# Transposing ten of sixteen groups of rows with the DMA crossbar in place of TensorE and ScalarE

## The chip, the cores and the metric

The kernel runs on the eight cores of one Trainium2 chip. Each core works on its own two sequences of the batch of sixteen, with no traffic between cores. The metric is the device time of the slowest core in microseconds (us). Each core has TensorE (PE in the rows, its weight loads PEld), VectorE (DVE), ScalarE (ACT), GpSimd (POOL) and SyncE (SP), and 16 DMA engines that all queues share.

## The reference

```python
x = L0_attn_X                                    # (16, 4096, 1024) float32
xn = _layernorm(x, axis=-1)
Q = xn @ Wq + bq;  K = xn @ Wk + bk;  V = xn @ Wv + bv
S_ = jnp.tril(jnp.einsum('bqd,bkd->bqk', Q, K)) / jnp.sqrt(1024)
A = jax.nn.softmax(S_, axis=2)
out = jnp.einsum('bqk,bql->bql', A, V)           # A is summed over k and V over its rows, apart
h = gelu(einsum('bsd,fd->bsf', xn, _ternary(W1)) + b1)      # 4096 wide
ffn = einsum('bsf,df->bsd', h, _ternary(W2)) + b2
x = x + out + ffn
```

In `'bqk,bql->bql'` the index k stands in A alone, so the attention output is V times the sum of a row of the softmax. The kernel still computes every score, since it computes that sum from them.

## The kernel before, in words

Each core has 8192 rows of x, in sixteen **groups** of 512 rows (n or m = 0 to 15; eight to a sequence, `G = 8`), and each group in four tiles of 128 rows (q = 4n + i). The work has a prologue (weights loaded, the product of Wq and Wk), an **attention phase** up to about 768 us, and then two long phases of feed-forward products that read the normalized rows back from DRAM. The change touches the attention phase alone.

In the attention phase a group goes through these steps:

- `load_x` (SyncE's queue, L455): four loads of 512 KB into slots of x. Up to q = 23 there are eight slots; from q = 24 there are four, so the load of tile q waits for the normalization of tile q - 4.
- `stats` (VectorE, L661 to L667), `rstds` (ScalarE, L1025 and L1027), `norm` (VectorE, L677): the normalized tile is written in bf16 to `xnb`, which holds four tiles. VectorE then takes a dot product of each (`dot`, L683).
- `transpose` (TensorE, L1198): eight 128x128 transposes of a tile into a bank of PSUM; `evac_t` (ScalarE, L1059) copies the bank to `xnt`, which holds eight groups.
- `keep` (SyncE's queue, L460): a store of 1 MB of `xnt` to DRAM, for the later phases.
- `query` (TensorE, L1218): eight results of eight matmuls from the transposed group, copied out by ScalarE (L1046).
- `score` (TensorE, L1231): 4g + 4 results for the group's place g in its sequence, of eight matmuls each, the last four on the diagonal and narrower. VectorE takes the row maximum of each (`term`, L693) and ScalarE the exponential (L1036); only then is its bank free.

One list, `takers`, sets the order on TensorE, VectorE and ScalarE: s(n) are the scores of group n and q(n) its queries, and the list runs q(0), q(1), s(0), q(2), s(1), q(3), ..., s(5), q(7), s(6), s(7), q(8), q(9), s(8), q(10), ..., s(13), q(15), s(14), s(15). Each result takes the next of a ring of six banks, and TensorE waits for the bank that was used six results earlier. The tables `stats_at`, `norm_at`, `trans_at` and `dot_at` hang the other steps on results: group m's stats and norm on q(m-1) (for m = 9 on results 4 to 15 of s(7)), its transposes on the first four results of s(m-2) (for m = 8 and 9 on results 4 to 7 and 18 to 21 of s(7)). GpSimd loads the feed-forward weights in the same time, for ScalarE's sum of magnitudes (L1042) and VectorE's ternary conversion (L699, L702), both hung on results too.

SyncE's queue is one list in program order: `keep(n + 2)`, then `load_x(n + 4)`, each with its waits. An entry that waits holds up all behind it.

Of the kernel before, what the change touches and what calls it, by code (L numbers as in the profile page):

```python
# [42 lines left out]
def build_program(nc, B, SEQ):  # L43
    NG = B * G
    NT = 4 * NG
# [94 lines left out]
    xnb = r2[:, 4096:6144].bitcast(BF16)  # L140
# [58 lines left out]
    pe_t = sem("pe_t")  # L199
# [4 lines left out]
    pe_s = sem("pe_s")  # L204
# [9 lines left out]
    a_wq = sem("a_wq")  # L214
    a_xt = sem("a_xt")
# [15 lines left out]
    v_xn = sem("v_xn")  # L231
    v_wk = sem("v_wk")
# [27 lines left out]
    def tb(n):  # L260
        b, g = divmod(n, G)
        return b * 4 * 36 + 2 * g * (g + 1)
# [48 lines left out]
                norm_at["q", m - 1, (4, 5, 6, 7)[i]] = 4 * m + i  # L311


    trans_at, dot_at = {}, {}
    for m in range(2, NG):
        for i in range(4):
            if m == G:
                trans_at.setdefault((G - 1, 4 + i), []).append(4 * m + i)
                dot_at[G - 2, 2 * i] = 4 * m + i
            elif m == G + 1:  # L320
                trans_at.setdefault((G - 1, 18 + i), []).append(4 * m + i)
                dot_at[G - 1, 20 + 2 * i] = 4 * m + i
            elif m % G == 2:

                trans_at.setdefault((m - 2, (0, 1, 1, 2)[i]), []).append(4 * m + i)
                dot_at[m - 2, i] = 4 * m + i
            else:
                trans_at.setdefault((m - 2, i), []).append(4 * m + i)
                dot_at[m - 2, 2 * i] = 4 * m + i


# [117 lines left out]
    def sync_prog(sp):  # L449
        def load_x(n):  # L450
            for q in range(4 * n, 4 * n + 4):
                if q >= 8:

                    sp.wait_ge(v_xn, q - 8 + 1 if q < 28 else q - 4 + 1)
                sp.dma_start(x_tile(q), x_rows(q)).then_inc(d_x[x_slot(q)], 16)  # L455

        def keep(n):

            sp.wait_ge(a_xt, 4 * n + 4)
            sp.dma_start(xs_h.ap()[n * 128:(n + 1) * 128, :], xnt[:, (n % G) * 4096:(n % G + 1) * 4096]).then_inc(d_xs, 16)  # L460

        for o in range(8):
            sp.dma_start(wqf[:, o * 1024:o * 1024 + 512], wqt_h.ap()[o * 128:(o + 1) * 128, 0:512]).then_inc(d_wq[o], 16)
# [10 lines left out]
        keep(0)  # L474
        keep(1)
        load_x(3)
        for n in range(NG):
            if n + 2 < NG:
                keep(n + 2)
            if n == G - 1:  # L480
                sp.wait_ge(v_fin, 1)
                sp.dma_start(nm, nmi_h.ap()).then_inc(d_ini[0], 16)
                sp.dma_start(zc, zi_h.ap()).then_inc(d_ini[1], 16)
            if n + 4 < NG:
                load_x(n + 4)

        sp.wait_ge(v_rt, 1)
        for b in range(4):
# [1 line left out]
                         rrt[32 * b:32 * b + 32, :].rearrange("i (c j) -> i c j", c=2)).then_inc(d_rs, 16)  # L490

        sp.wait_ge(d_w2d, 16 * NFT)
        sp.wait_ge(pe_t, NT)
        sp.wait_ge(v_dot, NT)
        sp.wait_ge(v_w, 64)
        sp.wait_ge(pe_s, tb(NG))
# [6 lines left out]
        for i in range(NG):  # L503
            for v in range(4):
# [7 lines left out]
                if i < NG - 1:  # L512
# [4 lines left out]
                    c = 4 * i + v  # L517
# [33 lines left out]
        for k in range(NT):  # L551
            q = row_tile(k)
# [22 lines left out]
    def pool_prog(gp):  # L575
        def load_abs(k):
            if k >= 6:
                gp.wait_ge(a_abs, k - 5)
            s = 2 + k % 6
            gp.dma_start(absb[:, s * 1024:(s + 1) * 1024], w_src(k)).then_inc(d_abs[k % 6], 16)  # L580

        def load_tern(k):
            if k >= 3:
                gp.wait_ge(v_w, k - 2)
            gp.dma_start(stg[:, (k % 3) * 1024:(k % 3 + 1) * 1024], w_src(k)).then_inc(d_stg[k % 3], 16)

        for dst, src in ((bql[:], bq_h.ap()), (bkl[:], bk_h.ap())):
            gp.dma_start(dst, src).then_inc(d_b, 16)
        for dst, src in ((ident[:], id_h.ap()), (b1l[:], b1_h.ap()), (maskneg, mask_h.ap())):
            gp.dma_start(dst, src).then_inc(d_c, 16)  # L590

        gp.wait_ge(v_wk, 16)
        gp.wait_ge(d_x[3], 16)
        for k in range(6):
            load_abs(k)
        for kind, n, k in takers:
            if (kind, n, k) == ("s", 5, 0):

                gp.wait_ge(v_xn, 24)
                for i in range(3):  # L600
                    load_tern(i)
            for i in abs_at.get((kind, n, k), []):
                if i + 6 < 64:
                    load_abs(i + 6)
            for i in tern_at.get((kind, n, k), []):
                if i + 3 < 64:
                    load_tern(i + 3)
                if i >= 32:

                    gp.wait_ge(v_w, i + 1)  # L610
                    gp.dma_start(w2d_h.ap()[(i - 32) * 128:(i - 31) * 128, :], w_dst(i)).then_inc(d_w2d, 16)
        gp.wait_ge(v_w, 64)
        gp.wait_ge(pe_t, NT)
        gp.wait_ge(v_dot, NT)

        gp.wait_ge(v_df, 8)
        gp.wait_ge(v_fin, 2)

        def load_wv(j):
            gp.dma_start(wvt[j], wv_h.ap()[j * 128:(j + 1) * 128, :]).then_inc(d_wv, 16)  # L620

        for j in range(6):
            load_wv(j)


        w2_sums = ((w2sum(0), w2q(0, 1), w2q(0, 0), ALU.subtract), (w2sum(1), w2q(1, 1), w2sum(0), ALU.subtract),
                   (w2q(0, 1), w2q(1, 1), w2q(0, 1), ALU.subtract), (w2sum(2), w2q(1, 0), w2sum(1), ALU.subtract))
        for i in range(2, NG):
            gp.wait_ge(d_xr[i % 2], 16 * (i // 2))
            for n, (out, a, b) in enumerate(xn_sums(i)):  # L630
                if i > 2 or n > 0:
                    gp.wait_ge(p_xs, 4 * (i - 2) + n)
                gp.tensor_tensor(out, a, b, ALU.subtract).then_inc(p_xs, 1)  # L633
            if i - 2 < 4:
# [12 lines left out]
        gp.wait_ge(d_bb, 32)
        gp.wait_ge(v_hx, 4)
        for k in range(2, NT):
            gp.wait_ge(d_xo[k % 4], 16 * (k // 4 + 1))  # L650
            gp.tensor_tensor(xo[k % 4], xo[k % 4], b2b, ALU.add).then_inc(p_add, 1)  # L651


    def vector_prog(v):
# [15 lines left out]
        def norm(q):  # L670
            i = q % 4
            v.wait_ge(a_rs, q // 4 + 1)
            if q >= 4:

                v.wait_ge(pe_t, q - 3)
                v.wait_ge(v_dot, q - 3)
            v.tensor_scalar(xnb[:, i * 1024:(i + 1) * 1024], x_tile(q), mv[:, 2 * i:2 * i + 1], rstd[:, i:i + 1],  # L677
                            ALU.subtract, ALU.mult).then_inc(v_xn, 1)
# [338 lines left out]
    def scalar_prog(a):  # L1017
# [31 lines left out]
        def evac_t(q):  # L1049
            n, i = divmod(q, 4)  # L1050
            if n >= G:

                a.wait_ge(d_xs, 16 * (n - G + 1))
            elif n == 2:

                a.wait_ge(v_wk, 16)
            slot = xnt[:, (n % G) * 4096:(n % G + 1) * 4096].rearrange("p (j c) -> p j c", j=NJ)
            a.wait_ge(pe_t, q + 1)
            a.activation(slot[:, :, i * 128:(i + 1) * 128], bank16(4 + q % 2).rearrange("p (j c) -> p j c", j=NJ), AF.Copy  # L1059
                         ).then_inc(a_xt, 1)  # L1060

# [58 lines left out]
        for m in range(NFT):  # L1120
            f = m // 2 + 16 * (m % 2)
# [70 lines left out]
    def tensor_prog(t):  # L1192
        def transpose(q):
            t.wait_ge(v_xn, q + 1)
            if q >= 2:
                t.wait_ge(a_xt, q - 1)
            for j in range(NJ):
                k = t.transpose(bank16(4 + q % 2)[:, j * 128:(j + 1) * 128],  # L1198
                                xnb[:, q % 4 * 1024 + j * 128:q % 4 * 1024 + (j + 1) * 128], ident[:])
            k.then_inc(pe_t, 1)  # L1200
# [11 lines left out]
        def query(n, e):  # L1212
            slot = (n % G) * 4096
            b = bank(ring("q", n, e))
            t.wait_ge(a_xt, 4 * n + 4)
            bank_free("q", n, e)
            for j in range(NJ):
                k = t.matmul(b, aw[:, j * 1024 + e * 128:j * 1024 + (e + 1) * 128],  # L1218
                             xnt[:, slot + j * 512:slot + (j + 1) * 512], start=j == 0, stop=j == NJ - 1)
            k.then_inc(pe_q, 1)  # L1220
# [328 lines left out]
```

## Time and profile before

| | |
|---|---|
| three timed runs | 2551.25, 2785.03, 3048.09 us |
| profiled execution | 2541.58 us |
| its span (slowest core; cores 2535.0 to 2540.0) | 2540.0 us |
| TensorE busy | 2506.2 us, 99% of the span |
| VectorE, ScalarE, GpSimd busy | 62%, 38%, 17% |
| share of the chain that ended last on PE | 98% |
| granted TensorE clock of the cores | 0.998 to 1.000 |

The profile counts a matmul from its start to its modelled end, and these overlap, so a busy TensorE is not TensorE at its peak; the distance from one start to the next is what a matmul costs. Starts are in microseconds from the start of the span. The stage of a row is found by its line: a run of L1218 is a q(n), and the runs of L1231 after it are an s(n).

### The profile page before, as it was taken

The page shows a single profiled execution, that of the slowest core. Times are in us where ns is not written, and L with a number is a line of the kernel's source. Part 1 is how long each engine was busy: PE and PEld are TensorE (multiplying, and loading weights), DVE is VectorE, ACT ScalarE, POOL GpSimd, SP SyncE. Part 2 cuts the span into 40 slices and gives each one's busy share as a digit, 9 for nine tenths or more (in the row PEclk, how much of TensorE's full clock was granted, in tenths as well). Part 3 has the DMA queues.
Part 4 walks back from the last instruction along what each step waited for, and adds up shares of the span by engine and source line. Part 5 has one row for each costly group of instructions (what it writes and reads, how often), then busy time and mean ns, then how long its engine had stood idle before and what let it go on. Part 6 is the DMA issues. An engine that isn't in the chain of part 4 may idle for free.

```text
span 2540.0 us, 43942 instructions; the slowest of 8 cores (2535.0 to 2540.0 us)
## 1 busy us (share of the span) xinstructions
PE 2506.2 (99%) x15513; PEld 1492.0 (59%) x15595; DVE 1569.0 (62%) x2428; ACT 957.1 (38%) x2173; POOL 427.5 (17%) x327
## 2 busy tenths in 40 slices
PE   7999999999999999999999999999999999999999
PEld 3544444554444888888888887444444444444444
DVE  4655786678677555555555556766665666666663
ACT  3677666555444556555565554000000000000000
POOL 0011110001120455121121110111111111111110
PEclk9999999999999999999999999999999999999999
DMA  9566764443343422322232233355555554554453
GB/s 261 191 202 207 226 202 146 147 128 124 107 127 121 142 100 101 118 116 101 101 117 108 109 108 105 116 154 154 158 171 173 169 170 156 162 153 154 153 154 101
DMA packets 104374, 369.32 MB, mean 145 GB/s; under 512 B 11440, under 2 KB 27840, under 8 KB 90592
## 3 DMA queue, kind: packets, MB, share of 16 engines
q1 hardware_dynamic: 64448, 227.99, 26.3%
q0 software_dynamic: 21280, 73.50, 10.1%
q10 hardware_dynamic: 18432, 65.02, 8.4%
q8 instruction: 129, 2.11, 0.4%
q14 instruction: 85, 0.70, 0.1%
HBM read 251.09 MB, written 117.47 MB: 145 GB/s over the span
## 4 chain that ended last, share of the span: by engine, by line
PE 98%; DMA 1%; DVE 1%; issue 0%; ACTq 0%; ACT 0%; DVEq 0%
PE ps L1421 30%; PE ps L1340 29%; PE ps L1231 18%; PE ps L1218 9%; PE ps L1429 7%; PE ps L1330 2%; PE ps L1198 1%; PE ps L1240 1%; DMA w2s<-wkt 1%; PE ps L1393 0%; ACTq L1064 0%; PE ps L1235 0%; PE ps L1247 0%; DVE r L875 0%; ACT xnt L1059 0%
## 5 line engine op out<-in xcount | busy, mean ns | idle before, releaser
L1340 PE MATMUL ps<-xnt,w1s 128*128 128x256 bf16 (+1 forms) x3840 | 478.2, 273 | 0.1
L1231 PE MATMUL ps<-xnt,r 128*128 128x512 bf16 (+3 forms) x2252 | 466.0, 361 | 2.3
L836 DVE COPY ps<-ps 128x512 f32<-128x512 f32 x360 | 251.8, 700 | 339.2 <-PE ps L1340 335.1
L1151 ACT ACTIVATE r<-ps,b1l 128x256 f16<-128x256 f32 x944 | 369.1, 479 | 208.5 <-DVE ps L840 208.5
L1340 PEld LDWEIGHTS ps<-xnt,w1s 128*128 128x128 fp8e4 x3840 | 375.7, 98 | 44.0 <-issue 0.3
L1169 ACT ACTIVATE ps<-ps 128x512 f32<-128x512 f32 x96 | 55.9, 582 | 905.3 <-PE ps L1429 841.8
L1340 PE MATMUL ps<-xnt,w2s 128*128 128x256 f16 (+1 forms) x2880 | 373.2, 273 | 1.0 <-DVE ps L836 1.0
L1231 PEld LDWEIGHTS ps<-xnt,r 128*128 128x128 bf16 x2304 | 216.9, 98 | 221.9
L1340 PEld LDWEIGHTS ps<-xnt,w2s 128*128 128x128 fp8e4 x2880 | 281.7, 98 | 33.8 <-issue 1.2
L693 DVE TENSOR_REDUCE r<-ps 128x1 f32<-128x512 f32 (+3 forms) x288 | 183.7, 644 | 167.4 <-PE ps L1231 163.9
L1036 ACT ACTIVATE ps<-ps,r 128x512 f32<-128x512 f32 (+3 forms) x288 | 179.9, 625 | 156.2 <-DVE r L693 155.5
L1218 PE MATMUL ps<-xnt,r 128*128 128x512 bf16 x1002 | 223.8, 381 | 2.9 <-ACT xnt L1059 1.5
L633 POOL TENSOR_TENSOR xnt<-xnt 128x1024 f16<-128x1024 bf16 x56 | 118.8, 2121 | 466.9 <-DMA xnt<-xs 460.9
L1218 PEld LDWEIGHTS ps<-xnt,r 128*128 128x128 bf16 x1024 | 100.3, 98 | 122.1 <-issue 3.9
L840 DVE TENSOR_TENSOR ps<-ps,r 128x512 f32<-128x512 f32 x240 | 154.6, 690 | 0.0
L651 POOL TENSOR_TENSOR r<-r 128x1024 f32<-128x1024 f32 x32 | 77.7, 2430 | 441.0 <-DMA r<-x 373.0
L651 POOL TENSOR_TENSOR w2s<-w2s,r 128x1024 f32<-128x1024 f32 x30 | 72.8, 2425 | 388.9 <-DMA w2s<-x 388.9
L1046 ACT ACTIVATE r<-ps,csb 128x512 bf16<-128x512 f32 x128 | 87.4, 686 | 98.9 <-PE ps L1218 98.7
L1421 PE MATMUL ps<-r,xnt 128*128 128x512 fp8e4 x528 | 119.5, 379 | 0.0
L1421 PE MATMUL ps<-r 128*128 128x512 fp8e4 x528 | 119.5, 379 | 0.0
L1421 PE MATMUL ps<-xnt 128*128 128x512 fp8e4 x520 | 117.8, 379 | 0.0
L1421 PE MATMUL ps<-xnt,w2s 128*128 128x512 fp8e4 x512 | 115.7, 379 | 0.0
(151 smaller groups left out, 2771.2 us busy)
## 6 DMA issues: line engine op xcount, KB each, us to landing
hs<-r SPq DMA_DIRECT2D x60, 1024.0 KB, 4.2
r<-x SPq DMA_DIRECT2D x93, 512.0 KB, 5.7
xnt<-xs SPq DMA_DIRECT2D x30, 1024.0 KB, 6.3
w1s<-hs ACTq DMA_DIRECT2D x60, 512.0 KB, 9.2
r<-hs ACTq DMA_DIRECT2D x60, 512.0 KB, 8.0
w2s<-x SPq DMA_DIRECT2D x35, 512.0 KB, 5.0
w2s<-w1t POOLq DMA_DIRECT2D x32, 512.0 KB, 6.9
xs<-xnt SPq DMA_DIRECT2D x16, 1024.0 KB, 4.6
```

The source lines that it names most:

```text
L633: gp.tensor_tensor(out, a, b, ALU.subtract).then_inc(p_xs, 1)
L651: gp.tensor_tensor(xo[k % 4], xo[k % 4], b2b, ALU.add).then_inc(p_add, 1)
L693: v.reduce_max(nm[:, col:col + 1], bank(ring("s", n, k), w), axis=AX.X, negate=True).then_inc(v_mx, 1)
L836: v.tensor_copy(bank(fbank(R, dst)), bank(fbank(R, src))).then_inc(v_k, 1)
L840: v.tensor_tensor(b, b, esb[:, R % 2 * 512:(R % 2 + 1) * 512], ALU.add).then_inc(v_c, 1)
L1036: a.activation(src, src, AF.Exp, bias=nm[:, col:col + 1], accum_out=zc[:, col:col + 1]).then_inc(a_e, 1)
L1151: a.activation(h6(hc(i, u // 2))[:, :, g, t % 4, h], w, AF.Gelu, bias=b1l[:, t + 16 * g:t + 16 * g + 1]).then_inc(a_g, 1)
L1218: k = t.matmul(b, aw[:, j * 1024 + e * 128:j * 1024 + (e + 1) * 128], xnt[:, slot + j * 512:slot + (j + 1) * 512], start=j == 0, stop=j == ...
L1231: m = t.matmul(b, qt[:, o:o + 128], xnt[:, c * 4096 + j * 512:c * 4096 + j * 512 + w], start=j == 0, stop=j == NJ - 1)
L1340: k = t.matmul(bank(fbank(R, which))[:, q * 256:(q + 1) * 256], w[:, j, f * 128:(f + 1) * 128], x[:, j, :], start=fresh and q == 0 and j = ...
L1421: k = t.matmul(out, a(f), b[:, f, :], start=fresh and f == 0, stop=f == 15 and P < 2, skip_group_check=True)
L1429: k = t.matmul(out, va(j), vb(j), start=False, stop=j == 3, skip_group_check=True)
```

## The change

Groups 5 to 9 and 11 to 15 are transposed by DMA; groups 0 to 4 and 10 stay with TensorE and ScalarE (`by_pe`). SyncE's queue gets four transposes (`dma_start_transpose`, one for a tile of 128 x 1024 bf16, 256 KB) for each of the ten groups, which read `xnb` and write `xnt`. Every reader of the old semaphores waits for the new ones `d_t` instead: the norm of the next group, `keep`, the queries of the group. The order of SyncE's queue changes: for a group by DMA it is transposes of m, load of x of m + 1, `keep(m)`; for group 10 it is `keep(10)`, then the load of x of 11. From group 8 on, the transposes of a group also wait until the scores of group 7 that read its slot of `xnt` are done.

```diff
+    def by_pe(n):
+        return n < 5 or n == G + 2
+
+    tiles_pe = [q for q in range(NT) if by_pe(q // 4)]
+    turned = {q: i + 1 for i, q in enumerate(tiles_pe)}
+
+    def crossed(n):
+        return sum(not by_pe(g) for g in range(n + 1))
...
         def keep(n):
 
-            sp.wait_ge(a_xt, 4 * n + 4)
+            if by_pe(n):
+                sp.wait_ge(a_xt, turned[4 * n + 3])
+            else:
+                for i in range(4):
+                    sp.wait_ge(d_t[i], 16 * crossed(n))
             sp.dma_start(xs_h.ap()[n * 128:(n + 1) * 128, :], xnt[:, (n % G) * 4096:(n % G + 1) * 4096]).then_inc(d_xs, 16)
+
+        def transpose(q):
+
+            n, i = divmod(q, 4)
+            sp.wait_ge(v_xn, q + 1)
+            if crossed(n) == 1 and i == 0:
+
+                sp.wait_ge(v_wk, 16)
+                sp.wait_ge(a_wq, 16)
+            if n >= G and i == 0:
+
+                sp.wait_ge(d_xs, 16 * (n - G + 1))
+                sp.wait_ge(pe_s, tb(G - 1) + 4 * (n - G + 1))
+            slot = xnt[:, (n % G) * 4096:(n % G + 1) * 4096].rearrange("p (j c) -> p j c", j=NJ)
+            sp.dma_start_transpose(slot[:, :, i * 128:(i + 1) * 128], xnb[:, i * 1024:(i + 1) * 1024]).then_inc(d_t[i], 16)
...
-        for n in range(NG):
-            if n + 2 < NG:
-                keep(n + 2)
-            if n == G - 1:
+        for m in range(2, NG):
+            if m == G + 2:
                 sp.wait_ge(v_fin, 1)
...
-            if n + 4 < NG:
-                load_x(n + 4)
+            if by_pe(m):
+                keep(m)
+            else:
+                for i in range(4):
+                    transpose(4 * m + i)
+            if m + 2 < 7:
+                load_x(m + 2)
+            elif 7 <= m + 1 < NG:
+                load_x(m + 1)
+            if not by_pe(m):
+                keep(m)
...
-                v.wait_ge(pe_t, q - 3)
+                if by_pe(q // 4 - 1):
+                    v.wait_ge(pe_t, turned[q - 4])
+                else:
+                    v.wait_ge(d_t[i], 16 * crossed(q // 4 - 1))
...
         def query(n, e):
             slot = (n % G) * 4096
             b = bank(ring("q", n, e))
-            t.wait_ge(a_xt, 4 * n + 4)
+            if by_pe(n):
+                t.wait_ge(a_xt, turned[4 * n + 3])
+            else:
+                for i in range(4):
+                    t.wait_ge(d_t[i], 16 * crossed(n))
```

The first place is SyncE's queue from the load of x of group 8 to that of group 10. `xs` is the DRAM copy, `r` holds the slots of x and `xnb`; `v_xn` counts normalized tiles, `a_xt` transposed ones, `pe_s` scores. Before:

```order
L455 DMA r<-x 128x1024 [waits v_xn] x4
L460 DMA xs<-xnt 128x4096 [waits a_xt]
L455 DMA r<-x 128x1024 [waits v_xn] x4
L460 DMA xs<-xnt 128x4096 [waits a_xt]
L455 DMA r<-x 128x1024 [waits v_xn] x4
```

The same stretch now:

```order
L488 DMA_TRANSPOSE xnt<-r 128x8x128 [waits v_xn] x4
L464 DMA r<-x 128x1024 [waits v_xn] x4
L473 DMA xs<-xnt 128x4096 [waits d_t0,d_t1,d_t2,d_t3]
L488 DMA_TRANSPOSE xnt<-r 128x8x128 [waits v_xn,d_xs,pe_s]
L488 DMA_TRANSPOSE xnt<-r 128x8x128 [waits v_xn] x3
L464 DMA r<-x 128x1024 [waits v_xn] x4
L473 DMA xs<-xnt 128x4096 [waits d_t0,d_t1,d_t2,d_t3]
L488 DMA_TRANSPOSE xnt<-r 128x8x128 [waits v_xn,d_xs,pe_s]
L488 DMA_TRANSPOSE xnt<-r 128x8x128 [waits v_xn] x3
L464 DMA r<-x 128x1024 [waits v_xn] x4
```

The loads of x of group 9 (the second `L464` row) stood behind the normalization of group 8; they now stand behind group 8's four transposes as well, the first of which waits for `pe_s`, the fourth score of s(7).

The second place is TensorE at q(10) and s(9), up to the diagonal. Before:

```order
L1218 MATMUL ps<-xnt,r 128x512 x64
L1231 MATMUL ps<-xnt,r 128x512 x8
L1198 MATMUL ps<-ident_sb,r 128x128 x8
L1231 MATMUL ps<-xnt,r 128x512 x8
L1198 MATMUL ps<-ident_sb,r 128x128 x8
L1231 MATMUL ps<-xnt,r 128x512 x8
L1198 MATMUL ps<-ident_sb,r 128x128 x8
L1231 MATMUL ps<-xnt,r 128x512 x8
L1198 MATMUL ps<-ident_sb,r 128x128 x8
L1231 MATMUL ps<-xnt,r 128x128
```

The same now:

```order
L1262 MATMUL ps<-xnt,r 128x512 x64
L1275 MATMUL ps<-xnt,r 128x512 x32
L1275 MATMUL ps<-xnt,r 128x128
L1279 MATMUL ps<-r,ident_sb 128x128
L1275 MATMUL ps<-xnt,r 128x128 x7
```

The four blocks of eight transposes are gone, and the four scores stand back to back. Each of the eight results of q(11) now waits for four `d_t` and its bank, where it waited for `a_xt` and its bank.

## Rows read from the trace of the kernel before

**Rows 1.** The page: busy time of TensorE, and the chain that ended last.

```profile
PE 2506.2 (99%) x15513; PEld 1492.0 (59%) x15595; DVE 1569.0 (62%) x2428; ACT 957.1 (38%) x2173; POOL 427.5 (17%) x327
PE 98%; DMA 1%; DVE 1%; issue 0%; ACTq 0%; ACT 0%; DVEq 0%
```

**Rows 2.** Waits of TensorE: who waited <- for whom: total us, times, longest.

```profile
PE ps L1240 <- DVE w1s L757: 15.7, 4, 11.6
PE ps L1330 <- ACT r L1125: 2.9, 1, 2.9
```

**Rows 3.** Groups of instructions: count | busy us, mean ns of one | idle before.

```profile
L1198 PE MATMUL ps<-ident_sb,r 128*128 128x128 bf16 x512 | 38.6, 219 | 1.2 <-ACT xnt L1059 1.2
L693 DVE TENSOR_REDUCE r<-ps 128x1 f32<-128x512 f32 (+3 forms) x288 | 183.7, 644 | 167.4 <-PE ps L1231 163.9
L1036 ACT ACTIVATE ps<-ps,r 128x512 f32<-128x512 f32 (+3 forms) x288 | 179.9, 625 | 156.2 <-DVE r L693 155.5
```

**Rows 4.** TensorE's timeline, start of s(5): start, us from first start to last end.

```profile
212.70 1.89 PE L1231 MATMUL ps<-xnt,r 128*128 128x512 bf16 x8
214.42 0.61 PE L1198 MATMUL ps<-ident_sb,r 128*128 128x128 bf16 x8
214.87 1.89 PE L1231 MATMUL ps<-xnt,r 128*128 128x512 bf16 x8
...
221.39 20.94 PE L1231 MATMUL ps<-xnt,r 128*128 128x512 bf16 x95
...
242.22 0.66 PE L1231 MATMUL ps<-xnt,r 128*128 128x128 bf16 x8
```

**Rows 5.** SyncE's queue in order of time: the issues of L455 and L460.

```profile
311.87 2.50 SPq L455 DMA_DIRECT2D r<-x  x4
378.74 0.33 SPq L460 DMA_DIRECT2D xs<-xnt  x1
...
441.16 2.50 SPq L455 DMA_DIRECT2D r<-x  x4
451.57 0.33 SPq L460 DMA_DIRECT2D xs<-xnt  x1
```

**Rows 6.** TensorE's timeline in s(7), at the first transposes of group 8.

```profile
359.83 10.31 PE L1231 MATMUL ps<-xnt,r 128*128 128x512 bf16 x46
369.98 0.61 PE L1198 MATMUL ps<-ident_sb,r 128*128 128x128 bf16 x8
```

**Rows 7.** VectorE's timeline: the first stats of group 9.

```profile
370.25 0.69 DVE L693 TENSOR_REDUCE r<-ps 128x1 f32<-128x512 f32 x1 [1.03 <-PE ps L1231]
370.85 1.27 DVE L661 BATCH_NORM_STATS2 bst<-r 128x6 f32<-128x512 f32 x2
```

**Rows 8.** The loads of x: all of L455, then those of 387 to 394 us.

```profile
L455 SPq DMA_DIRECT2D r<-x x61: 327/328/1407, 28.7 to 566.5; - x61
...
DMA to landing us min/median/max: 3.9/6.7/7.3
```

**Rows 9.** DMA issues: KB each, median us from issue to landing.

```profile
xnt<-wqt SPq DMA_DIRECT2D x16, 256.0 KB, 12.2
```

**Rows 10.** VectorE's timeline: the norms of groups 5, 11, 12 and 13.

```profile
166.48 2.26 DVE L677 TENSOR_SCALAR r<-r,mv,rstd 128x1024 bf16<-128x1024 f32 x3 [1.97 <-ACT rstd L1027]
460.56 2.98 DVE L677 TENSOR_SCALAR r<-r,mv,rstd 128x1024 bf16<-128x1024 f32 x4 [0.89 <-ACT rstd L1027]
487.57 2.98 DVE L677 TENSOR_SCALAR r<-r,mv,rstd 128x1024 bf16<-128x1024 f32 x4 [1.97 <-ACT rstd L1027]
521.55 2.98 DVE L677 TENSOR_SCALAR r<-r,mv,rstd 128x1024 bf16<-128x1024 f32 x4 [1.97 <-ACT rstd L1027]
```

**Rows 11.** TensorE's timeline: the starts of q(5), q(11), q(12) and q(13).

```profile
198.88 1.46 PE L1218 MATMUL ps<-xnt,r 128*128 128x512 bf16 x6
...
479.08 13.98 PE L1218 MATMUL ps<-xnt,r 128*128 128x512 bf16 x63
...
513.28 13.76 PE L1218 MATMUL ps<-xnt,r 128*128 128x512 bf16 x62
...
553.95 6.42 PE L1218 MATMUL ps<-xnt,r 128*128 128x512 bf16 x29
```

**Rows 12.** Busy time by stretch (247 to 302 us): PE, PEld, DVE, ACT, POOL, clock, DMA share, GB/s.

```profile
246.70:301.50 54.80, 54.51 (x290) 26.95 (x294) 43.38 (x68) 34.32 (x76) 8.83 (x17) 1.00 0.74 225
```

**Rows 13.** The chain that ended last, its longest piece, in the feed-forward phase.

```profile
830.31 732.01 PE ps L1340 x6704
```

More of the change, by code:

```diff
@@ L184, in build_program @@
     d_xs = sem("d_xs")
+    d_t = [sem(f"d_t{i}") for i in range(4)]
     d_ini = [sem("d_ini0"), sem("d_ini1")]
@@ L311, in build_program @@
                 norm_at["q", m - 1, (4, 5, 6, 7)[i]] = 4 * m + i
+    def by_pe(n):
[4 more added lines that the diff above has]
+        return sum(not by_pe(g) for g in range(n + 1))
     trans_at, dot_at = {}, {}
     for m in range(2, NG):
+        if by_pe(m):
+            for i in range(4):
+                trans_at.setdefault((m - 2, (0, 1, 1, 2)[i] if m % G == 2 else i), []).append(4 * m + i)
         for i in range(4):
             if m == G:
-                trans_at.setdefault((G - 1, 4 + i), []).append(4 * m + i)
                 dot_at[G - 2, 2 * i] = 4 * m + i
             elif m == G + 1:
-                trans_at.setdefault((G - 1, 18 + i), []).append(4 * m + i)
                 dot_at[G - 1, 20 + 2 * i] = 4 * m + i
             elif m % G == 2:
-                trans_at.setdefault((m - 2, (0, 1, 1, 2)[i]), []).append(4 * m + i)
                 dot_at[m - 2, i] = 4 * m + i
             else:
-                trans_at.setdefault((m - 2, i), []).append(4 * m + i)
                 dot_at[m - 2, 2 * i] = 4 * m + i
@@ L483, in sync_prog @@
                 sp.dma_start(zc, zi_h.ap()).then_inc(d_ini[1], 16)
-            if n + 4 < NG:
-                load_x(n + 4)
+            if by_pe(m):
+                keep(m)
[8 more added lines that the diff above has]
+                keep(m)
         sp.wait_ge(v_rt, 1)
@@ L492, in sync_prog @@
         sp.wait_ge(d_w2d, 16 * NFT)
-        sp.wait_ge(pe_t, NT)
+        sp.wait_ge(pe_t, len(tiles_pe))
         sp.wait_ge(v_dot, NT)
@@ L612, in pool_prog @@
         gp.wait_ge(v_w, 64)
-        gp.wait_ge(pe_t, NT)
+        gp.wait_ge(pe_t, len(tiles_pe))
+        for i in range(4):
+            gp.wait_ge(d_t[i], 16 * crossed(NG - 1))
         gp.wait_ge(v_dot, NT)
@@ L1057, in evac_t @@
             slot = xnt[:, (n % G) * 4096:(n % G + 1) * 4096].rearrange("p (j c) -> p j c", j=NJ)
-            a.wait_ge(pe_t, q + 1)
+            a.wait_ge(pe_t, turned[q])
             a.activation(slot[:, :, i * 128:(i + 1) * 128], bank16(4 + q % 2).rearrange("p (j c) -> p j c", j=NJ), AF.Copy
@@ L1194, in transpose @@
             t.wait_ge(v_xn, q + 1)
-            if q >= 2:
-                t.wait_ge(a_xt, q - 1)
+            if turned[q] > 2:
+                t.wait_ge(a_xt, turned[q] - 2)
             for j in range(NJ):
@@ L1214, in query @@
             b = bank(ring("q", n, e))
-            t.wait_ge(a_xt, 4 * n + 4)
+            if by_pe(n):
+                t.wait_ge(a_xt, turned[4 * n + 3])
+            else:
+                for i in range(4):
+                    t.wait_ge(d_t[i], 16 * crossed(n))
             bank_free("q", n, e)
@@ L1323, in tensor_prog @@
         t.wait_ge(v_w, 32)
-        t.wait_ge(a_xt, NT)
         for m in range(NFT):
```

## The prediction, made before the changed kernel was run

> **What bounds the kernel.** I read the page first: TensorE is busy 99% of the span, and the chain that ended last is 98% TensorE [rows 1]. Its waits come next, since a gap is what a change can take or add: the longest is 15.7 us in the prologue and the next 2.9 us in the feed-forward phase [rows 2]. Neither is in the attention phase up to 768 us, where the ten groups lie. So TensorE's instructions set the time there, what is taken off TensorE is gained in full, and any wait the change puts in front of TensorE is paid in full. ScalarE's copies (L1059) are off the path and their removal is worth nothing by itself. Whether the gain holds in the later phases: they are a chain of TensorE too, so an earlier start moves them whole.
>
> **What leaves TensorE.** I take the cost of a tile's transposes from starts, not from busy time. In s(5) a score without transposes is (242.22 - 221.39) / 12 = 1.736 us (twelve results of eight; one of the 96 matmul records is missing), and one with a block of eight transposes behind it is 214.87 - 212.70 = 2.17 us [rows 4]. A block costs 0.434 us, and forty blocks 17.4 us, all on the path. As an upper bound, busy time gives 38.6 x 320 / 512 = 24.1 us [rows 3].
>
> **What comes to SyncE's queue.** Forty transposes. The trace has none, so two numbers are unknown: h, the time from one transpose to when the queue can take its next entry (its pace), and how long the last one takes to land. For h the low end is a plain issue, 0.33 us, and the high end the median landing of a load of the same 256 KB, 12.2 us, measured among the crowd of weight loads of the prologue [rows 8, 9]. The longest hold of a plain issue is 1.41 us [rows 8]. I take h = 1.4 us, my choice and no measurement: I assume that a transposed tile is more work to issue than a plain one, which puts it nearest to the longest hold of a plain one, and 12.2 us belongs to 24 loads issued in a row. For landing I take 5.5 us, between the 3.9 and 6.7 us of loads twice its size [rows 8].
>
> **Where the transposes' time is hidden.** A group by DMA is normalized in q(m-1) and needed at q(m), with all of s(m-2) between. The shortest such window is group 11's (s(9) has only eight results). The times below are the profile's own, with what the removed blocks before them take off where it matters.
>
> *Place A, x of group 9.* Its load was issued at 311.87 us, straight after group 8's norms [rows 5]. Now it stands behind transposes of group 8 that wait for the fourth score of s(7). The transposes of TensorE at 369.98 stand behind the fifth score [rows 6], so the fourth ends near 369.98 - 1.74 = 368.3. The load's first tile lands at 368.3 + 4h + 0.3 + 6.7 [rows 8]. VectorE wants that tile right after the row maximum of the fifth score, at 370.85 [rows 7], so it stands still, and behind it stand the maxima of the sixth score and all later ones. TensorE can go on for six banks: the twelfth score would start at 369.98 + 6 x 1.736 = 380.4, and needs the bank of the sixth. That is free at landing + 1.3 (stats) + 0.64 (maximum) + 0.63 (exponential) [rows 3, 7], 2.6 us. The stall is 368.3 + 4h + 7.0 + 2.6 - 380.4 = 4h - 2.5 us: 3.1 us at h = 1.4, none at h = 0.33. It happens once; afterwards VectorE has work of 2.7 us for each pair of results of 3.5 us and catches up.
>
> *Place B, group 11.* The load of x of 11 was issued at 441.16, and now stands behind `keep(10)`, at 451.57 [rows 5]. Its last tile lands near 461.5 (0.3 us, four issues in 2.5 us, 7.3 us to land), its norms begin near 464.5 instead of 460.56 [rows 10] and the first is done at 465.5. q(11) would start at 479.08 [rows 11] less four blocks, 477.3. The last of four transposes is issued at 465.5 + 3h and has landed 5.5 us later: the stall is 3h - 6.3 us, so none up to h = 2.1, and none at 1.4. ScalarE, which waits in q(10) for group 11's variances, is held some 4 us longer than before, within its six banks.
>
> *Other groups.* Group 5 has 198.88 - 167.3 = 31.6 us, group 12 23.2 us and group 13 29.9 us [rows 10, 11] (norms begin 0.8 us before the first tile is done, and 1.7 us is taken off for the removed blocks of 12 and 13). At h = 1.4 a group needs 4.2 + 5.5 = 9.7 us. Cost: nothing. The cover is the scores between, and it is gone when a tile takes over six microseconds.
>
> *Waits on TensorE.* Each of 80 query results now waits for four semaphores instead of one, all long reached. In the feed-forward phase a weight load and its matmul pass in 732.01 / 6704 = 0.109 us [rows 13], so an instruction can be taken in 0.055 us, and the 0.217 us of a pair here leaves room for two more. I cost it at nothing; with three more waits and no room at all it would be 80 x 0.16 = 13 us, and that is the bound.
>
> **The sum.** -17.4 (blocks) + 3.1 (place A) + 0 (place B) + 0 (waits) = -14.3 us. Against the profiled execution's own 2541.58 us (span 2540.0) that is 2527.3 us. The three timed runs spread over 500 us, so their median, 2785.03, says nothing on a change of this size; the lowest, 2551.25, is 9.7 us above the profiled one, and the range allows for that.
>
> **A rule beside it.** The sum holds h at 1.4 us on no direct row. The Trainium skill (Advanced Engine Details and Errata, X-Bar Transpose) has crossbar transposes run at 350 to 400 GB/s; as an estimate from that page, 256 KB take 0.7 us, place A costs nearly nothing and the sum would be -17 us. No row here shows a transpose, so neither is tested yet.
>
> **Rivals.**
> 1. *The gain is given back at places A and B* (h of 2.5 to 8 us). For it: the transposes share 16 DMA engines that are already busy 0.74 at 225 GB/s in 247 to 302 us [rows 12]. Against: around place A only the magnitude loads run. At h = 4: A 13.5, B 5.7, sum +1.8, 2543 us. At h = 5: 17.5 + 8.7 - 17.4 = +8.8, 2550 us. The gain is used up at 4h - 2.5 + 3h - 6.3 = 17.4, h = 3.7.
> 2. *The crossbar is slow, and q(m) waits for it group after group* (slower). If a tile takes the 12.2 us of rows 9 and they go one by one, a group takes 48.8 us. Group 5 is late by 17.2, place A costs 46.3, place B 465.5 + 48.8 - 477.3 = 37.0, group 12 25.6 and group 13 18.9: 145 us, less 17.4 is +128, 2669 us or more, with the other groups left out. It is slower by 2% (+51 us) from h = 8.3 us, where these five give 1.6, 30.7, 21.4, 10.0 and 3.3. Against it: rows 9 is a crowded queue, where 256 KB loads waited for each other. The Trainium skill speaks for it: VectorE: DVE Perf Modes, The three transpose paths, times a 128x128 block at 1309 ns by the crossbar against 390 ns by TensorE, and advises TensorE where PSUM will do; an estimate from that page is eight blocks of 1.3 us in a row, 10.5 us a tile, and about +93 us. The trace has TensorE's own block at 0.434 / 8 = 0.054 us in the stream [rows 4], far under the page's 390 ns, so its figures are single operations with their latency and I give them little weight as a pace.
> 3. *Contention*: the transposes of groups 6, 7 and 8 push the weight loads of GpSimd back, and ScalarE and VectorE wait for these. Twelve tiles of 256 KB at 225 GB/s are 14 us [rows 12]; all of it on the path gives -14.3 + 14 = 0, 2541 us. Against: loads are six and three deep.
>
> **Chances and range.** Forecast 0.58, rival 1 0.24, rival 2 0.09, rival 3 0.07, something else 0.02. The low end is 2518 us, the upper bound of the gain (24.1 us). The high end takes in rival 1 at h = 5 (2550) and the 9.7 us between executions: 2561. A change within 2% (51 us) is about what a measurement of this kernel can't tell from none. Forecast, rivals 1 and 3 are all within it: 0.90; slower 0.09; faster by 2% would need three times all that the blocks can give: 0.01.
>
> **What would show each step.** L1198's row should fall from 512 matmuls to 192 and TensorE's busy time by about 15 us. The issue rows of the transposes give h directly, as the distance of one to the next in a group whose norms are done. Place A shows as a wait of TensorE's L1275 for ScalarE and of VectorE's stats for the load of x, once, near 375 us. Place B shows as a wait of L1262 for DMA; I expect none, at q(11) or elsewhere. I am wrong if a tile paces at over 2 us, if L1262 waits at several groups, or if the queries' results lie more than 1.74 us apart without a wait.

## The result: a third of the forecast gain

The change takes 2547.15 us (median of 20 runs, 2539.98 to 3045.15) where the kernel before takes 2550.51 (20 runs as well). In some executions of either kernel the cores of one half of the chip run at a lower clock throughout, which is why the times reach 3045 us; the ratio leaves these out. It is 0.9983, with a 95% interval of 0.9976 to 0.9990. That is some 4 us gained, where 14.3 had been forecast.

The profiled execution of the change took 2546.65 us. Its page, busy times and the chain of work that ended last, by engine (before in [rows 1]):

```profile
PE 2505.0 (98%) x15275; PEld 1476.6 (58%) x15275; DVE 1554.1 (61%) x2428; ACT 920.9 (36%) x2133; POOL 427.9 (17%) x327
...
PE 96%; SPq 1%; DMA 1%; DVE 1%; issue 0%; ACT 0%; DVEq 0%; ACTq 0%
```

The chain was 98% TensorE and is 96%, and SyncE's queue (SPq) is in it for the first time. Next the groups of instructions on TensorE (line, operation, count | busy us, mean ns | idle before, and what ended it):

```profile
L1275 PE MATMUL ps<-xnt,r 128*128 128x512 bf16 (+3 forms) x2304 | 473.7, 366 | 9.5 <-ACT ps L1076 9.5
...
L1238 PE MATMUL ps<-ident_sb,r 128*128 128x128 bf16 x192 | 14.2, 219 | 1.2 <-ACT xnt L1099 1.2
```

The transposes have gone from 512 matmuls to 192, as in [rows 3], but the scores (L1275, which was L1231) now have 9.5 us of idle time ahead of them. The list of waits says that this is one wait (who waited <- for whom: total us, times, longest). Every core has it once, each with its own length. Core 6, then core 0, then core 3:

```profile
PE ps L1275 <- ACT ps L1076: 9.5, 1, 9.5
```

```profile
PE ps L1275 <- ACT ps L1076: 10.2, 1, 10.2
```

```profile
PE ps L1275 <- ACT ps L1076: 4.2, 1, 4.2
```

I then followed core 6, the slowest, back from that wait. The timeline of SyncE's queue on it (start, us, instruction), at groups 5, 6, 8, 9 and 11:

```profile
168.56 8.01 SPq L488 DMA_TRANSPOSE xnt<-r  x4
...
207.61 5.39 SPq L488 DMA_TRANSPOSE xnt<-r  x4
213.09 2.69 SPq L464 DMA_DIRECT2D r<-x  x4
...
370.01 12.18 SPq L488 DMA_TRANSPOSE xnt<-r  x4
382.29 3.24 SPq L464 DMA_DIRECT2D r<-x  x4
...
400.02 9.16 SPq L488 DMA_TRANSPOSE xnt<-r  x4
...
479.80 5.39 SPq L488 DMA_TRANSPOSE xnt<-r  x4
```

Four transposes hold the queue for 5.4 us at most groups, for 7 to 9 us at groups 5, 9 and 13, where nothing behind them is needed soon, and for 12.2 us at group 8. Only then do the loads of x of group 9 go out. Each instruction's hold of the queue (min/median/max in ns) and the time to landing, at group 6 and then at group 8:

```profile
L488 SPq DMA_TRANSPOSE xnt<-r x4: 1243/1282/1303, 207.6 to 211.7; - x4
...
DMA to landing us min/median/max: 3.3/4.0/8.9
```

```profile
L488 SPq DMA_TRANSPOSE xnt<-r x4: 1262/2712/5217, 370.0 to 380.9; - x4
...
DMA to landing us min/median/max: 3.1/8.0/11.1
```

What follows on the other engines, core 6 (in brackets the idle time before, and what ended it):

```profile
388.66 1.28 DVE L698 BATCH_NORM_STATS2 bst<-r 128x6 f32<-128x512 f32 x2 [16.21 <-DMA r<-x]
389.86 1.27 DVE L733 TENSOR_REDUCE r<-ps 128x1 f32<-128x512 f32 x2
390.63 0.66 ACT L1076 ACTIVATE ps<-ps,r 128x512 f32<-128x512 f32 x1 [17.30 <-DVE r L733]
...
391.55 1.86 PE L1275 MATMUL ps<-xnt,r 128*128 128x512 bf16 x4 [9.54 <-ACT ps L1076]
```

VectorE stands 16.2 us for x of group 9, where it had the tile at once in [rows 7]; then come one maximum and one exponential, a bank is free, and TensorE goes on after 9.5 us. This is place A of the prediction, link by link. The last view is busy time by stretch on core 6 (columns as in [rows 12]: PE, PEld, DVE, ACT, POOL, granted clock, DMA share, GB/s):

```profile
361.00:382.00 21.00, 21.00 (x99) 9.37 (x97) 9.12 (x14) 8.20 (x24) 3.51 (x6) 1.00 0.97 213
382.00:391.50 9.50, 0.01 (x1) 0.00 (x0) 2.84 (x5) 0.87 (x3) 0.00 (x0) 0.76 0.80 233
391.50:400.00 8.50, 8.45 (x27) 3.31 (x28) 8.29 (x19) 7.21 (x19) 1.05 (x2) 0.67 0.77 275
400.00:410.00 10.00, 10.00 (x42) 4.21 (x41) 5.68 (x9) 7.51 (x19) 1.05 (x2) 0.85 0.97 197
410.00:430.00 20.00, 20.00 (x105) 9.81 (x104) 18.42 (x27) 11.83 (x30) 1.58 (x3) 0.95 0.77 243
```

Two things are to be seen. While group 8's transposes are issued, the DMA engines are busy 0.97. And after TensorE's idle stretch the granted clock is 0.67, 0.85 and 0.95 where it had been 1.00. TensorE is busy there and slower. Finer stretches of core 6 take these means apart; the last is from q(2), long before:

```profile
386.90:397.20 10.30, 5.65 (x14) 2.05 (x15) 8.44 (x15) 6.21 (x16) 1.05 (x2) 0.50 0.91 334
402.10:410.00 7.90, 7.90 (x32) 3.29 (x31) 3.90 (x7) 5.41 (x13) 0.53 (x1) 0.81 1.14 236
416.70:421.60 4.90, 4.90 (x20) 2.00 (x19) 4.80 (x8) 3.03 (x7) 0.53 (x1) 0.81 1.04 401
102.40:109.10 6.70, 6.70 (x27) 2.74 (x26) 3.01 (x5) 3.69 (x8) 0.74 (x1) 0.81 0.98 311
```

So the clock is low in two ways. It is 0.50, the level of 1.2 GHz, in a stretch that begins inside the wait and outlasts it. And it is 0.81, which is neither of its two levels, in stretches before which TensorE was busy; one of them lies ahead of every transpose by DMA.

From the starts of the stages on TensorE's timeline I worked out what each core paid. s(6) + s(7) took 102.5 us before; less its eight blocks of transposes that is 99.0. What is over 99.0 is the wait, and the rest. "Hold" is how long group 8's four transposes held SyncE's queue. "At 0.50" and "at 0.81" are what the low clock costs, the length of the busy stretches times one minus their clock; the two add up to the rest within 0.2 us.

| core | 0 | 1 | 2 | 3 | 4 | 5 | 6 | 7 |
|---|---|---|---|---|---|---|---|---|
| hold, us | 12.9 | 12.4 | 10.1 | 9.1 | 6.9 | 8.4 | 12.2 | 10.1 |
| s(6) + s(7), us | 113.8 | 113.2 | 107.9 | 106.1 | 106.9 | 103.9 | 114.6 | 109.0 |
| TensorE's wait | 10.2 | 9.3 | 7.4 | 4.2 | 3.7 | 3.7 | 9.5 | 5.1 |
| the rest | 4.6 | 4.9 | 1.5 | 2.9 | 4.2 | 1.2 | 6.1 | 4.9 |
| of it at 0.50, after the wait | 1.8 | 2.1 | 1.5 | 2.9 | 3.0 | 0 | 2.8 | 1.7 |
| of it at 0.81 | 2.8 | 2.8 | 0 | 0 | 1.2 | 1.2 | 3.4 | 3.4 |
| q(0) to s(14), us | 611.0 | 609.8 | 603.1 | 601.5 | 608.6 | 603.1 | 616.7 | 612.8 |

The last row was 612 before (610.8 to 612.5, and 611.9 to 612.2 on cores 0, 3 and 6). On core 3: -17.4 + 7.1 = -10.3, measured -10.7. On core 0: -17.4 + 14.8 and 1.4 at place B give -1.2, measured -1.1. The 1.4 us show as a wait of the first query of group 11 for a bank, which ScalarE's exponential frees:

```profile
PE ps L1262 <- ACT ps L1076: 1.3, 1, 1.3
```

So a core that pays little keeps most of the gain, and the metric takes the one that pays most. On cores 4 to 7 several stages from q(2) to q(7) were longer too, on core 6 by 8.1 us in all, at the granted clock of 0.81. q(2) and q(3) lie before the first transpose by DMA at 168.6 us, and a second execution of the same kernel (experiment 5) did not show it, nor did the trace of any other run. What brings the 0.81 about stays open.

### The profile page after: what moved, and what is told of

Its sections match the earlier page's. It is cut to its first block, busy times and chain, and to the rows that moved or that the text cites. A ratio compares the mean times of both kernels' runs of the same rounds, so it can differ in the third digit from the quotient of the medians.

```text
span 2545.1 us, 43565 instructions; the slowest of 8 cores (2526.0 to 2545.1 us)
## 1 busy us (share of the span) xinstructions
PE 2505.0 (98%) x15275; PEld 1476.6 (58%) x15275; DVE 1554.1 (61%) x2428; ACT 920.9 (36%) x2133; POOL 427.9 (17%) x327
## 3 DMA queue, kind: packets, MB, share of 16 engines
q0 software_dynamic: 21280, 73.50, 10.4%
## 4 chain that ended last, share of the span: by engine, by line
PE 96%; SPq 1%; DMA 1%; DVE 1%; issue 0%; ACT 0%; DVEq 0%; ACTq 0%
PE ps L1464 30%; PE ps L1383 29%; PE ps L1275 18%; PE ps L1262 9%; PE ps L1472 7%; PE ps L1373 2%; DMA xnt<-wqt 1%; SPq L488 0%; PE ps L1284 0%; PE ps L1436 0%; PE ps L1238 0%; SPq L491 0%; SPq L496 0%; SPq L493 0%; DMA r<-x 0%
## 5 line engine op out<-in xcount | busy, mean ns | idle before, releaser
L1275 PE MATMUL ps<-xnt,r 128*128 128x512 bf16 (+3 forms) x2304 | 473.7, 366 | 9.5 <-ACT ps L1076 9.5
L1275 PEld LDWEIGHTS ps<-xnt,r 128*128 128x128 bf16 x2304 | 220.5, 99 | 248.0 <-issue 33.6
L1262 PE MATMUL ps<-xnt,r 128*128 128x512 bf16 x1024 | 229.2, 385 | 1.5 <-ACT xnt L1099 1.5
L1262 PEld LDWEIGHTS ps<-xnt,r 128*128 128x128 bf16 x1024 | 100.9, 99 | 124.8 <-issue 18.0
```

The lines of the kernel that those rows point to most:

```text
L1275: m = t.matmul(b, qt[:, o:o + 128], xnt[:, c * 4096 + j * 512:c * 4096 + j * 512 + w], start=j == 0, stop=j == NJ - 1)
```

## The experiments

Theory: group 8's transposes hold SyncE's queue, x of group 9 is late behind them, and TensorE pays the wait and afterwards a lower clock. Rival: the transposes' own traffic, or the added waits, slow TensorE, and the order of the queue is not what matters. Each run was measured on one chip beside the kernel before.

**1. x of group 9 goes out before group 8's transposes.**

```diff
+            early = m == G
+            if early:
+                load_next()          # the two load_x branches, moved into a function
             if by_pe(m):
...
+            if not early:
+                load_next()
```

> The changed kernel with one change in SyncE's queue: the loads of x of group 9 are issued before the four transposes of group 8, not behind them. Theory (place A): the ten groups do give 17.4 us on TensorE, and what was given back lies in s(6) and s(7), by the wait for x of group 9 (3.7 to 10.2 us by core) and by a lower granted clock that follows it (1 to 6 us). Then every core's stretch from the start of s(6) to q(8) is 99.0 us (102.5 before less eight blocks of 0.434), TensorE has no wait of over 1 us in the attention phase but at q(11), the granted clock there is 1.00, and the time is 15 to 17 us under the kernel before, ratio near 0.994. Rival (contention or the crossbar itself takes TensorE's time, or the lower clock comes from the transposes): the stretch stays at 104 to 115 us or the clock stays at 0.67 to 0.9 after 380 us, and the ratio stays at 0.998.

Measured: 2526.0 us beside 2544.08, ratio 0.9932 (0.9917 to 0.9947), some 17 us. s(6) + s(7) is 98.9 us on all eight cores. The queue on core 1 and its windows:

```profile
304.83 2.72 SPq L464 DMA_DIRECT2D r<-x  x4
361.45 12.12 SPq L488 DMA_TRANSPOSE xnt<-r  x4
```

```profile
361.00:382.00 21.00, 21.00 (x99) 9.53 (x98) 15.46 (x28) 13.80 (x36) 1.69 (x4) 1.00 1.12 258
382.00:391.50 9.50, 9.50 (x46) 4.32 (x45) 5.78 (x8) 6.66 (x16) 0.42 (x1) 1.00 0.97 211
```

The transposes hold the queue 12.1 us as before, at a DMA share of 1.12 and 0.97, and nobody waits: TensorE is busy throughout at a clock of 1.00. What costs is not the slow transposes but what stands behind them. The rival falls, and the clock of 0.50 goes with the wait. (The 0.81 is gone too, but so it is in every later run.) The only thing left is s(9) with the wait behind it, 12.2 to 13.8 us on four cores instead of 11.5.

**2. The same, and x of group 11 before `keep(10)`.** It asks whether that rest of s(9) and q(11) is place B.

```diff
-            early = m == G
+            early = m in (G, G + 2)
```

> As the one before, and the loads of x of group 11 are issued before the store of group 10 too. Theory: this removes the late norms of group 11, which cost cores 0 and 1 of the changed kernel 1.4 and 1.0 us in s(9); s(9) is 11.5 us on every core (13.3 before less four blocks), and the time is at most 1 us under that of the kernel with group 9's loads first. Rival: s(9) was long by the transposes of group 11 themselves; then it stays at 12.5 to 12.9 us on some cores.

Measured: 2525.52 us beside 2544.08, ratio 0.9929 (0.9914 to 0.9944). s(9) is 11.5 us on all cores, and q(0) to s(14) takes 593.0 to 594.7 us, 17.3 to 19 below the 612 of before; the blocks were put at 17.4. The rest was place B, up to 2.3 us on one core of experiment 1; in the time of the whole the two can't be told apart.

**3. The kernel before, with x of group 9 late and no transposes by DMA.** The load waits until the eleventh score of s(7).

```diff
+            if n + 4 == G + 1:
+                sp.wait_ge(pe_s, tb(G - 1) + 11)
             if n + 4 < NG:
                 load_x(n + 4)
```

> The kernel before, all transposes on TensorE, with one wait added: the loads of x of group 9 wait for the eleventh score of s(7). Theory: a late x alone makes the stall, and the lower clock follows TensorE's idle time whoever causes it. The load is issued when the eleventh score is done, near 382 us; 0.3 + 6.7 us later it lands, 2.6 us later the bank is free near 392, and TensorE, which runs out of banks near 382, waits some 9 to 10 us; afterwards the granted clock is under 1 for some 10 to 30 us and the stretch of s(6) and s(7) is 102.5 + 10 + 3 to 6 = 116 to 119 us. Rival (the crossbar pulls the clock down): the stretch is 112 to 113 us, with the clock back at 1.00 at once.

Measured in one run: 2552.44 us beside 2544.08. TensorE's wait is 6.3 to 8.5 us, and s(6) + s(7) 110.7 to 113.3 us where it was 102.5; less the wait, 1.7 to 3.1 us are over. Core 2, its wait (L1233 and L1038 are the scores and their exponentials here) and its windows:

```profile
PE ps L1233 <- ACT ps L1038: 7.4, 1, 7.4
```

```profile
382.00:391.00 9.00, 1.60 (x6) 0.45 (x5) 4.15 (x7) 2.17 (x5) 0.00 (x0) 0.69 0.62 234
391.00:401.00 10.00, 10.00 (x37) 4.05 (x36) 9.46 (x20) 9.91 (x26) 1.96 (x3) 0.77 0.63 191
401.00:411.00 10.00, 10.00 (x63) 5.12 (x62) 5.72 (x9) 8.57 (x21) 0.53 (x1) 1.00 0.98 320
```

A late x alone makes the same wait, and a clock of 0.77 after it, without any crossbar. Both are smaller than I had expected: the first tile of x landed in 3.2 to 5.4 us, where I had counted 6.7, and the clock was back at 1.00 some 10 us after the wait, where core 6 of the change had 0.95 for 20 us more. That 0.95 was made of the stretches at 0.81, and there is none of them here: all that is over is at 0.50. So this run shows that the 0.50 needs no transpose, and says nothing of the 0.81.

**4. The change, without weight loads of GpSimd around group 8.** It asks why the transposes hold the queue twice as long there. The weights' steps are hung on other results.

```diff
-        free = [t for t in takers if (t[0] == "s" and first <= t[1] < last and t[2] >= 4)
+        free = [t for t in takers if (t[0] == "s" and first <= t[1] < last and t[2] >= 4
+                                      and not (t[1] == 6 and t[2] >= 18 or t[1] == 7 and t[2] < 8))
...
-            (t[1] in (5, 6) or t[1] == 7 and t[2] > 16 or 11 <= t[1] < 15 or t[1] == 15 and t[2] < 28)]
+            (t[1] == 5 or t[1] == 6 and t[2] < 16 or t[1] == 7 and t[2] > 16 or 11 <= t[1] < 15 or t[1] == 15 and t[2] < 28)]
```

> The changed kernel with its order of queues, but the places on which the feed-forward weights are loaded and converted leave out the last ten results of s(6) and the first eight of s(7) (the same work, spread over the other results). Theory: the four transposes of group 8 took 3.0 us each and not 1.35 because GpSimd's weight loads fill the DMA engines there; without these they pace at 1.3 to 1.4 us, land in 3 to 4 us, and the wait for x of group 9 is 4 x 1.35 - 2.5 = 2.9 us on every core. Rival (the pace there is set by something else, the other cores or TensorE's own reads of the same memory): it stays near 3 us and the wait at 4 to 10 us.

In the change itself the two queues share the engines as follows, on core 6 (packets, MB, share of the 16 engines; q1 is SyncE's queue, q0 GpSimd's with the weights): while group 6 is transposed, 207.6 to 213 us, hold 5.4 us, and while group 8 is, 370 to 382.2 us, hold 12.2 us.

```profile
q1 hardware_dynamic: 3118, 0.78, 86.7%
q0 software_dynamic: 73, 0.23, 11.0%
```

```profile
q0 software_dynamic: 601, 2.14, 59.4%
q1 hardware_dynamic: 3047, 0.76, 48.7%
```

The same transposes, some 3,100 packets, get 87% of the engines in the one place and 49% in the other.

Measured here, in one run, 2538.05 us beside 2544.08. Core 4, group 8's transposes (hold in ns, landing in us), and the data moved from 361 to 368 us, in which q0 has nothing:

```profile
L489 SPq DMA_TRANSPOSE xnt<-r x4: 1243/1278/1289, 362.4 to 366.5; - x4
...
DMA to landing us min/median/max: 3.2/3.3/5.6
```

```profile
q1 hardware_dynamic: 3371, 0.84, 62.6%
```

With the weights away, every transpose of group 8 holds the queue 1.23 to 1.30 us, on all cores, as at group 6. TensorE waits 0.8 to 3.3 us; the formula of the prediction gives 4 x 1.35 - 2.5 = 2.9 on every core. The sum was not tested by it: the weights' steps came in other places, and q(8) + q(9) took 28.9 to 34.8 us instead of 27.8 (core 4 has a wait of 3.4 us for a sum of magnitudes there).

**5. The change once more, unaltered**, for the lower clock in q(2) to q(7).

> The changed kernel once more, unaltered, for the spread over executions. Theory: the wait for x of group 9 and the lower clock after it are in every execution (stretch of s(6) and s(7) 103 to 115 us on each core, against 99.0 without them), while the lower clock of cores 4 to 7 in q(2), q(3), q(4) and q(7) of the first profile (14.5 to 15.0 us for 13.8) is not the change's: q(2) and q(3) lie ahead of the first transpose by DMA. So here most cores have 13.8 us there. Rival: the lower clock in these stretches belongs to the change; then it is back on the same cores.

Measured in one run: 2533.72 us beside 2542.25. q(2) to q(7) take 13.8 us each on all cores (14.0 for q(6)), and no core has a stretch at 0.81, so that part does not come with every execution of the change. Place A is there again: hold 8.7 to 10.2 us, waits 3.8 to 7.8, the rest 1.4 to 2.9, all of it at 0.50, and q(0) to s(14) 600.1 to 603.9 us, 8 to 12 below 612. That is between the first measurement and the forecast; being one run it has no interval.

**6. x of group 9 after two of group 8's transposes.** What stands ahead of the load is then halved.

```diff
                 for i in range(4):
                     transpose(4 * m + i)
+                    if m == G and i == 1:
+                        load_x(m + 1)
```

> The changed kernel with the loads of x of group 9 behind two of the four transposes of group 8. Theory: the wait of TensorE is (number of transposes ahead of the loads) x (their pace there, 2 to 3.5 us) - 2.5 us, so it falls from 3.7 to 10.2 us (four ahead) to 1 to 5 us (two ahead), about 3 us in the median core, and the stretch of s(6) and s(7) to 100 to 105 us. Rival: what delays the loads is the wait for the fourth score alone, or the crowd of loads in the DMA engines, not the transposes' hold of the queue; then the wait stays at 4 to 10 us.

Measured in one run: 2529.94 us beside 2542.25. Two transposes hold the queue 5.2 to 6.2 us, TensorE waits 1.0 to 4.1 us (7.8 at most in experiment 5), s(6) + s(7) is 100.1 to 105.9 us. It lies between the change and experiment 1, as a cost that grows with the hold has to.

**7. Groups 3 to 15 by DMA, x of group 9 first.** If blocks are all that counts, twelve more blocks are 5.2 us more.

```diff
-        return n < 5 or n == G + 2
+        return n < 3
...
+            early = m in (G,)
```

> Groups 3 to 15 by DMA (thirteen of sixteen: 3, 4 and 10 too), and x of group 9 loaded ahead of group 8's transposes. Theory: each further group takes 1.74 us off TensorE as long as its four transposes (1.3 us each, 3.3 us to land) fit between its norms and its queries; group 10 has 9 us from its first norm to q(10) and needs 3.9 + 3.3 = 7.2 us, group 3 has about 11 us. So 5.2 us less than with ten groups: 21 to 23 us under the kernel before, ratio 0.991 to 0.992. Rival: group 10's or 3's transposes are late and the gain is given back in waits of q(10) and q(3); ratio 0.993 or above.

Measured: 2517.9 us beside 2542.25, ratio 0.9917 (0.9899 to 0.9934), 21 us. s(1), s(2) and s(8) are 1.8 us shorter than in experiment 1 (s(1) of core 0 by 0.8), and q(0) to s(14) is 587.6 to 589.3 us. On core 0 there is the first wait of a query for a transpose:

```profile
PE ps L1269 <- DMA xnt<-r: 0.8, 1, 0.8
```

**8. Groups 2 to 15 by DMA**, otherwise as 7.

```diff
-        return n < 3
+        return n < 2
```

> As the one with thirteen groups, and group 2 too, whose window is s(0) with four short results: 95.2 - 86.0 = 9.2 us for 3.9 + 3.3 us of transposes if the DMA engines are free, but 512 KB loads land in 7 to 9 us there, so the queue is crowded. Theory: between -1.7 us and +3 us against thirteen groups: no measurable gain. Rival: it fits and the ratio falls by another 0.0007.

Measured: ratio 0.9902 (0.9886 to 0.9917), some 25 us. s(0) takes 4.9 to 6.8 us where 4.6 would be free of waits, and the queries wait 0.2 to 3.0 us for transposes. q(0) to s(14) is 586.3 to 592.1 us, and the two intervals overlap: the fourteenth group brings nothing that can be measured. Seven and eight are the fastest kernels of the study, some 21 to 25 us under the kernel before and 17 to 21 under the change, by the ratios.

## Why the prediction was wrong, point by point

- **What bounds the kernel, and the blocks at -17.4 us: right.** Stages that lost four blocks are 1.8 us shorter each, and in experiment 2, with nothing else in the way, 17.3 to 19 us are gone from q(0) to s(14).
- **Place A: the mechanism right, its term mis-sized, and this is the step that failed.** The place, the chain from x through the maximum and the exponential, and even the formula hold: "hold - 2.5" gives 10.4, 9.9, 7.6 and 9.7 us on cores 0, 1, 2 and 6, and 10.2, 9.3, 7.4 and 9.5 were measured. (On cores 3, 4, 5 and 7 it gives 0.7 to 2.5 us too much. On 3, 5 and 7 x landed in 3.9 to 4.2 us, faster than the 6.7 us of [rows 8].) What was wrong is h at group 8. I chose 1.4 us for all places; measured were 1.35 us at most groups, and 1.7 to 3.2 us per transpose there. So the term was 3.1 us in the sum and 3.7 to 10.2 us on the chip (3.8 to 7.8 in experiment 5), and the slowest core decides. Experiment 4 shows the cause: without GpSimd's weight loads the pace is 1.35 us there too.
- **Where the profile of before spoke of it.** Rival 1 says that "around place A only the magnitude loads run", and counts them against a crowd. They were the crowd, with some loads for the ternary conversion beside them: in the kernel before, core 6 issues four of the one kind and two of the other from 361 to 382 us. In that stretch, the DMA share is 0.59 on core 0 and 0.70 on core 6, where GpSimd's queue alone has 61.9% of the engines. A tile takes 1.37 us of all the engines (below), four take 5.5 us, and in the 0.38 that is left on core 6 that is an estimate of 14 us, where 12.2 was measured. The share could be read before; the 1.37 us could not.
- **A term was missing: the clock after the wait.** It was not in the sum. At 0.50 it cost up to 3.0 us in the first measurement, 1.4 to 2.9 in experiment 5. Experiments 1 and 3 show that it follows TensorE's idle time and needs no transpose.
- **What place A does not explain.** In experiment 5 the slowest core, core 5, pays 7.8 us of wait and 1.4 at 0.50, 9.2 us where the sum had 3.1; that is 6.1 us, and the run misses the forecast gain by 5.8 (8.5 for 14.3). The first measurement misses it by 10. What is over goes with the 0.81, which took 3.4 us in s(6) and s(7) and 8.1 us before them on core 6. The kernel before was slower in that measurement too (below), so not all of this shows in the difference. The forecast had no term for it, and no core has such a stretch in the trace of before.
- **Rival 1** has the mechanism that came, at h of 1.7 to 3.2 us and at one of its two places. Its own time, 2543 us at h = 4, is out by the missing clock in one direction and by place B in the other, so that it comes near the 2547 us is in part luck.
- **Place B at nothing: nearly.** It cost 1.0 and 1.4 us on two cores. It was not the transposes: no query waited for one. ScalarE and the norms of group 11 are late, and q(11) starts late for want of a bank, which experiment 2 takes away by loading x earlier. I had held ScalarE safe within its six banks.
- **The added waits at nothing: right.** q(11) takes 13.8 us before and after.
- **Landing at 5.5 us: safe.** It is 3.1 to 3.3 us where it is quiet (group 11 on core 6), and at group 8 the medians of the cores are 5.4 to 8.2 us and the longest 11.1; no query of the change waits for a transpose.
- **Rival 2 (slow crossbar): refuted.** No tile took 12.2 us of the queue, and 1.35 us is far from 8.3. (Its five terms at 8.3 give 67.0 - 17.4 = 49.6 us, so the 51 us begin at 8.4.) The Trainium skill (VectorE: DVE Perf Modes, The three transpose paths) has 1309 ns for one 128x128 block; here eight blocks leave every 1.35 us and land in 3.2 us, so the page's figure can't be the pace of a block in a stream; that it is the latency of one transfer is my reading.
- **Rival 3 (contention): the other way round.** Nothing waited for the weights; the transposes waited, and through them x.
- **The rule for a fast crossbar.** The Trainium skill (Advanced Engine Details and Errata, X-Bar Transpose) has 350 to 400 GB/s. 256 KB every 1.35 us are 194 GB/s, half of it, at which place A alone costs 2.9 us by the formula.
- **What would show each step.** The page gave the signs as they were written: 192 matmuls, one wait of L1275 for ScalarE, stats waiting for x, no wait of L1262 for DMA, and the falsifier "a tile paces at over 2 us", at group 8. TensorE's busy time fell by 1.2 us and not by 15: on core 6 the stretches at 0.50 and 0.81 in which it was busy lengthen it by 14.3 us (2.8 + 3.4 + 8.1).

Two things stay open. One is the clock of 0.81. In the first measurement it was not an accident of the profiled execution: in the fourteen executions behind the ratio, cores 4 to 7 of the change have a mean granted clock of 0.989 to 0.996 and cores 0 to 3 one of 0.995 to 0.999, and the slowest of cores 4 to 7 takes 2543.2 us (median) where the slowest of cores 0 to 3 takes 2531.0. The kernel before was slower there as well, 2547.2 to 2551.3 us, where it takes 2541.1 to 2545.0 beside the experiments, but the clock of its cores is not on record for that measurement. So something that acts on both kernels is likely, and whether the change adds to it no run here tells. The other is what sets holds and waits from core to core and from one execution to the next (at most 12.9 and 10.2 us in the first, 10.2 and 7.8 in experiment 5); nothing tried here does.

## What to carry to other kernels

A transfer that moves into a queue costs what stands behind it, so look at what follows it in that queue and who needs that next, and put urgent loads ahead: moving the loads of one group here was worth 13 us by the ratios and 9 against the single run of experiment 5, at least as much as the change had gained (4 and 8.5). Its hold is to be read from the DMA share of that very stretch, since a mean over another stretch says nothing of it. A wait of a busy TensorE is to be priced at more than its length (1.4 to 3.1 us more in experiments 3 and 5), and on eight cores at the worst core's.

## What the runs showed of the hardware

- Transposes by DMA fill the engines by themselves. In experiment 4 they alone took 62.6% of 16 engines over 7 us for 0.84 MB, so 4.38 x 0.262 / 0.84 = 1.37 us of all engines for a tile of 0.262 MB, and that is their pace, 1.35 us. A transpose holds its queue 1.23 to 1.30 us when nothing else runs, and up to 5.7 us in a crowd (a mean of 1.7 to 3.2 over the four of group 8), where a plain load of twice the size has 0.33 us [rows 8]. That the queue is held just until the engines have taken the tile is my reading of these numbers, and no run tested it alone.
- In experiments 3 and 5 every core's wait at place A, of 3.8 to 8.5 us, came with a granted clock of 0.50 that began in it or as it ended and outlasted it, at a cost of 1.4 to 3.1 us. In the first profile seven cores had it and core 5, whose wait was 3.7 us, had not.
- In the first profile of the change alone, the granted clock was 0.81 for 4 to 15 us at a time, with TensorE busy before, on cores 4 and 5, 6 and 7, and 0 and 1 at nearly the same times in each pair.
- The same program paid differently from core to core at the same place, 3.7 to 10.2 us.
